# One decoder block on one core: tokens loaded in three transfers, engines started on the weights alone

### What does this kernel compute?

```python
# x: (64, 128, 128) float32, 64 batches of 128 tokens
def _L0_attn_ref(hidden_states, attention_mask, rel_embeddings, Wq, bq, Wk, bk, Wv, bv, Wo, bo, ln_scale, ln_bias):
    q = split_heads(hidden_states @ Wq + bq)          # 16 heads of 8
    k = split_heads(hidden_states @ Wk + bk)
    v = split_heads(hidden_states @ Wv + bv)
    scores = jnp.einsum('bhqd,bhkd->bhqk', q, k) / scale
    pos_k = (rel_embeddings @ Wk + bk).reshape(2 * ATT_SPAN, nH, d)
    pos_k = jnp.transpose(pos_k, (1, 0, 2))
    c2p_att = jnp.einsum('bhqd,hpd->bhqp', q, pos_k)
    ...
    scores = scores + (c2p + p2c) / scale
    probs = jax.nn.softmax(scores, axis=-1)
    ctx = jnp.einsum('bhqk,bhkd->bhqd', probs, v)
    ...
    out = ctx @ Wo + bo + hidden_states
    ...                                               # layer norm
x = _layernorm(x + _L0_attn_ref(x, ...))
x = _layernorm(x + _L0_xattn_ref(x, ctx_768, ...))
x = _layernorm(x + _L0_ffn_ref(x, ...))
```

### What does the change do?

The load of `x` is split in three transfers: blocks 0, 1 and the rest. The first goes behind the set-up's weights; the sync engine waits for it, and then issues the second, `Wo`, the three vectors of the output, and the rest of `x`. TensorE, ScalarE and VectorE wait at the start for the set-up's weights alone; TensorE and VectorE wait for the late list ahead of the loop, GpSimd at the loop's first body. Five fills (the extra rows of `table`, `QN` and `KN`, and `V`) leave the constants that are waited for at the start, and follow GpSimd's copy of the first block, under a semaphore of their own.

```diff
@@ -39,7 +39,7 @@
 TAIL = CHUNKS // 2
 NORM_STEPS = (2, 3, 4, 5, 6, 7, 9)
 C2P_MID, P2C_MID = 47, 17
-CONSTS, TAB, BUILT = 21, 10, 4
+CONSTS, FILLS, TAB, BUILT = 16, 5, 10, 4
 DVE_CHUNKS = tuple((c, 1) for c in range(1, CHUNKS))
 ACT_CHUNKS = tuple((c, f) for c in range(CHUNKS) for f in range(2) if (c, f) not in DVE_CHUNKS)
 EARLY_MAX = range(6, 14)
@@ -212,7 +212,8 @@
         bO = bank("O")
         bM = bank("M")
 
-        loaded, consts = sem("loaded"), sem("consts")
+        loaded, late_in, x_in, consts, filled = (
+            sem(n) for n in ("loaded", "late_in", "x_in", "consts", "filled"))
         tab_ps, tab, built = sem("tab_ps"), sem("tab"), sem("built")
 
         xb, xT_ps, xT_ok, v_ps, vn_ok, v_ok, kd_ok = (
@@ -252,11 +253,13 @@
         loads += [(dr["bk"].rearrange("(g p) -> p g", g=NG), bkS[32 * a:32 * a + 32, :]) for a in range(3)]
         loads += [(dr["bq"].rearrange("(p a) -> p a", a=1), bq[:, :]), (dr["Wq"], Wq[:, :]), (dr["Wv"], Wv[:, :]),
                   (dr["bv"].rearrange("(a n) -> a n", a=1).to_broadcast([P, H]), bv_all[:, :])]
-        late = [(dr["x"].rearrange("b s h -> s b h"), X[:, 0:B, :]), (dr["Wo"], Wo[:, :]),
+        tokens = dr["x"].rearrange("b s h -> s b h")
+        late = [(dr["Wo"], Wo[:, :]),
                 (dr["bo"].rearrange("(a n) -> a n", a=1).to_broadcast([P, H]), bo_all[:, :]),
                 (dr["ln_scale"].rearrange("(a n) -> a n", a=1).to_broadcast([P, H]), scale_all[:, :]),
-                (dr["ln_bias"].rearrange("(a n) -> a n", a=1).to_broadcast([P, H]), bias_all[:, :])]
-        EARLY, LOADS = 16 * len(loads), 16 * (len(loads) + len(late))
+                (dr["ln_bias"].rearrange("(a n) -> a n", a=1).to_broadcast([P, H]), bias_all[:, :]),
+                (tokens[:, 2 * NB:B, :], X[:, 2 * NB:B, :])]
+        EARLY, LATE = 16 * len(loads), 16 * len(late)
 
         @block.sync
         def _(sp):
@@ -278,8 +281,14 @@
                                      src[32 * g:32 * g + 32, :]).then_inc(kn_in.sem, 16)
 
             with nc.allow_non_contiguous_dma(reason="bias columns, once"):
-                for src, dst in loads + late:
+                for src, dst in loads:
                     sp.dma_start(dst, src).then_inc(loaded, 16)
+                for n in range(2):
+                    sp.dma_start(X[:, n * NB:(n + 1) * NB, :], tokens[:, n * NB:(n + 1) * NB, :]).then_inc(x_in, 16)
+                    if n == 0:
+                        sp.wait_ge(x_in, 16)
+                for src, dst in late:
+                    sp.dma_start(dst, src).then_inc(late_in, 16)
             def body(i):
                 stack_queries(i, 1)
                 stack_keys(i, 1)
@@ -348,15 +357,21 @@
             const(pool.memset(low_rows[32:64, :], 1.0))
             const(pool.memset(low_rows[96:128, :], 1.0))
             const(pool.memset(PS, 0.0))
-            const(pool.memset(table[96:128, :, :, :, :], 0.0))
-            const(pool.memset(QN[96:128, :, :, :], 1.0))
-            const(pool.memset(KN[96:128, :, :, :], 1.0))
-            const(pool.memset(V[:, :, :, :], 0.0))
-            const(pool.memset(V[:, :, :, DH:DH + 1], 1.0))
             const(pool.memset(half[:, :], -0.5))
             assert n == CONSTS
-            pool.wait_ge(loaded, LOADS)
+            pool.wait_ge(x_in, 16)
             copy_block(0, 0)
+            pool.wait_ge(xb.sem, 1)
+            pool.memset(table[96:128, :, :, :, :], 0.0).then_inc(filled, 1)
+            pool.wait_ge(filled, 1)
+            pool.memset(QN[96:128, :, :, :], 1.0).then_inc(filled, 1)
+            pool.wait_ge(filled, 2)
+            pool.memset(KN[96:128, :, :, :], 1.0).then_inc(filled, 1)
+            pool.wait_ge(filled, 3)
+            pool.memset(V[:, :, :, :], 0.0).then_inc(filled, 1)
+            pool.wait_ge(filled, 4)
+            pool.memset(V[:, :, :, DH:DH + 1], 1.0).then_inc(filled, 1)
+            pool.wait_ge(filled, FILLS)
             pool.wait_ge(built, BUILT)
             spread_keys(0, 0)
             values_out(0, 0)
@@ -371,6 +386,9 @@
                                    ALU.subtract).then_inc(p_ok.sem, 1)
 
             def body(i, first=False, last=False):
+                if first:
+                    pool.wait_ge(x_in, 32)
+                    pool.wait_ge(late_in, LATE)
                 if not last:
                     copy_block(i, 1)
                 if not first:
@@ -500,7 +518,7 @@
                     .then_inc(w_ps.sem, 1)
 
             pe.wait_ge(consts, CONSTS)
-            pe.wait_ge(loaded, LOADS)
+            pe.wait_ge(loaded, EARLY)
             pe.sem_inc(et_ps.sem, et_ps.credit)
             pe.sem_inc(pv.sem, pv.credit)
             pe.sem_inc(oc_ps.sem, oc_ps.credit)
@@ -524,10 +542,13 @@
                                  table[0:K3, g, kind, :, :], start=True, stop=True)
             last.then_inc(tab_ps, 1)
             pe.wait_ge(built, BUILT)
+            pe.wait_ge(filled, FILLS)
             for n in range(TILES):
                 bucket_tile(0, 0, n)
             for c in range(CHUNKS):
                 position_chunk(0, 0, c)
+            pe.wait_ge(late_in, LATE)
+
             def body(i, last=False):
                 pe.wait_ge(ga_ok.sem, ga_ok.at(i, ga_ok.per))
                 pe.wait_ge(gd_ok.sem, gd_ok.at(i, gd_ok.per))
@@ -625,7 +646,7 @@
                 act.activation(OT[:, b % 2, ::-1], bM[:, b * S:(b + 1) * S], ACT.Copy).then_inc(ot_ok.sem, 1)
 
             act.wait_ge(consts, CONSTS)
-            act.wait_ge(loaded, LOADS)
+            act.wait_ge(loaded, EARLY)
             act.sem_inc(e_ok.sem, e_ok.credit)
             act.sem_inc(et_ok.sem, et_ok.credit)
             act.sem_inc(oc_ok.sem, oc_ok.credit)
@@ -794,7 +815,7 @@
             dve.sem_inc(r_ok.sem, r_ok.credit)
             dve.sem_inc(link_s.sem, link_s.credit)
             dve.wait_ge(consts, CONSTS)
-            dve.wait_ge(loaded, LOADS)
+            dve.wait_ge(loaded, EARLY)
             for a in range(3):
                 last = dve.tensor_copy(WkS[:, :, 32 * a:32 * a + 32], Wk[:, :].rearrange("p (g n) -> p g n", g=NG))
             step(last)
@@ -854,6 +875,7 @@
                 last = dve.tensor_scalar(bh[K3:P, m, :], (bS + bE)[m][K3:P, :], term[K3:P, 2:3], None, ALU.mult)
             last.then_inc(built, 1)
             dve.wait_ge(built, 3)
+            dve.wait_ge(filled, FILLS)
             for m in range(4):
                 kind, g = m // 2, m % 2 * 2
                 last = dve.tensor_tensor(table[K3:P, g:g + 2, kind, :, :].rearrange("p g j n -> p g (j n)"),
@@ -868,6 +890,8 @@
                 split_rows(0, 0, k)
             for c in range(CHUNKS):
                 evacuate(0, 0, c)
+
+            dve.wait_ge(late_in, LATE)
 
             def body(i, first=False, last=False):
                 for u in range(UNITS + TAIL):
```

### What does the profiler show before the change?

One profiled execution on the slowest core, in us unless ns is written; L12 is line 12 of the kernel. 1 busy time (PEld: TensorE's weight loads), 2 busy tenths in 40 slices (PEclk: granted clock), 3 DMA queues, 4 the chain that ended last, 5 costly groups with the idle time before them and its releaser, 6 DMA issues. The chain is left out here.

```text
span 2917.4 us, 64307 instructions
## 1 busy us (share of the span) xinstructions
PE 2411.7 (83%) x18180; PEld 1323.8 (45%) x18199; DVE 2223.2 (76%) x6591; ACT 2293.1 (79%) x4255; POOL 711.4 (24%) x565
## 2 busy tenths in 40 slices
PE   2777777777777724865779999999999999999997
PEld 1555555555555413642434444444444444444443
DVE  3677777777777667777558888888888888888887
ACT  1777777777777635333679999999999999999996
POOL 3334353344334400122411111111111111111114
PEclk7899999999999956988789999999999999999999
DMA  3000000000000010000011121121111211111113
GB/s 76 13 17 17 11 11 12 20 11 11 11 17 15 1 42 1 0 29 0 0 36 53 43 58 43 44 58 43 53 49 43 58 43 45 56 43 56 45 43 87
DMA packets 182540, 96.04 MB, mean 33 GB/s; under 512 B 22539, under 2 KB 179291, under 8 KB 182491
## 3 DMA queue, kind: packets, MB, share of 16 engines
q1 hardware_dynamic: 182491, 95.45, 11.7%
HBM read 78.10 MB, written 4.73 MB: 28 GB/s over the span
## 5 line engine op out<-in xcount | busy, mean ns | idle before, releaser
L1971 DVE TENSOR_TENSOR c_Hl<-c_HF,c_Hh 128x512 f16<-128x512 f32 x1028 | 679.6, 688 | 161.2 <-ACT c_Hh L1858 144.9
L1854 ACT ACTIVATE c_HF<-c_H,c_b 128x512 f32<-128x512 f32 x1028 | 710.6, 691 | 64.4 <-PE c_H L1793 44.4
L1858 ACT ACTIVATE c_Hh<-c_H,c_b 128x512 f16<-128x512 f32 x1028 | 706.1, 687 | 0.0
L1909 POOL TENSOR_TENSOR c_EX<-c_euler,c_D 128x16 f32<-128x16 f32 x65 | 188.6, 2902 | 1195.2 <-DVE c_D L1944 1195.2
L1791 PE MATMUL c_H<-c_Ch,SH 128*128 128x512 f16 x1028 | 390.7, 380 | 0.0
L1792 PE MATMUL c_H<-c_Cl,SH 128*128 128x512 f16 x1028 | 390.6, 380 | 0.0
L1793 PE MATMUL c_H<-c_Ch,SH 128*128 128x512 f16 x1028 | 390.5, 380 | 0.0
L1802 PE MATMUL c_Y<-c_Hh,SH 128*128 128x512 f16 x1024 | 388.1, 379 | 0.1
L1804 PE MATMUL c_Y<-c_Hl,SH 128*128 128x512 f16 x1024 | 388.1, 379 | 0.0
L1803 PE MATMUL c_Y<-c_Hh,SH 128*128 128x512 f16 x1024 | 388.1, 379 | 0.0
L709 DVE CUSTOM_DVE_ANT_0 a_T<-a_S,a_POS 128x128 f32<-128x128 f32 x1024 | 234.9, 285 | 70.0 <-PE a_S L451 63.1
(11 more groups left out here) (296 smaller groups left out, 4382.7 us busy)
## 6 DMA issues: line engine op xcount, KB each, us to landing
c_CWB<-c_rows SPq DMA_DIRECT2D x260, 256.0 KB, 4.1
a_QN<-a_QH SPq DMA_DIRECT2D x128, 32.0 KB, 1.8
a_KN<-a_KH SPq DMA_DIRECT2D x128, 32.0 KB, 1.8
out<-d_O SPq DMA_DIRECT2D x16, 256.0 KB, 2.3
a_QN<-a_QL SPq DMA_DIRECT2D x64, 32.0 KB, 1.9
a_KN<-a_KL SPq DMA_DIRECT2D x64, 32.0 KB, 1.8
CUR<-in_ctx SPq DMA_DIRECT2D x1, 1848.0 KB
c_rows<-c_CWR SPq DMA_DIRECT2D x65, 8.0 KB, 1.4
```

The costliest lines, as they stand in the source:

```text
L1854: act.activation(HF[:, k % 4, :], bH[k % 4][:, :], ACT.Gelu_apprx_tanh, bias=b1[:, g % EXPERTS, f:f + 1], scale=1.0 / WSCALE).then_inc(hf_ ...
L1858: act.activation(Hh[:, g % 2, f, :], bH[k % 4][:, :], ACT.Gelu_apprx_tanh, bias=b1[:, g % EXPERTS, f:f + 1], scale=1.0 / WSCALE).then_inc( ...
L1909: pool.tensor_tensor(EX[:, :, :].rearrange("p t e -> p (t e)"), euler[:, :], D[:, :, :].rearrange("p t e -> p (t e)"), ALU.pow).then_inc(e ...
L1971: dve.tensor_tensor(Hl[:, g % 2, f, :], HF[:, k % 4, :], Hh[:, g % 2, f, :], ALU.subtract)\
```

### How fast was the old version?

| | us |
|---|---|
| median of three runs | 2921.62 |
| lowest, highest | 2919.28, 2922.58 |
| profiled execution, its own time | 2919.2 |
| span of the profiled execution | 2917.4 |
| busy: TensorE matmul | 2411.7 (83%) |
| busy: ScalarE | 2293.1 (79%) |
| busy: VectorE | 2223.2 (76%) |
| busy: GpSimd | 711.4 (24%) |

### Faster or slower?

Change in run time: -0.42%.

| | median us | lowest to highest, runs |
|---|---|---|
| before | 2922.32 | 2919.28 to 2924.58, 8 |
| after | 2909.98 | 2905.9 to 2914.34, 8 |

The ratio after to before is 0.9958, 95% interval 0.9947 to 0.9969: 12.3 us or 0.42% faster, and the interval lies clear of 1. The profiled execution took 2906.36 us, its span is 2904.6 us against 2917.4 us before.

The account below looks back on a forecast made before the run. The set-up chain, held back by the transfer list with the whole of x, was taken to delay the loop. 2921.6 - 16.4 (earlier transposes) + 1 (fills slowing VectorE) = 2906 us, 8 times in 10 between 2901 and 2912 us.

Parts of the forecast that it names:

- The start: Set-up: block 0 lands at about 9.5 us, so TensorE transposes at about 10.3 us instead of 26.76 us, 16.4 us off.
- The set-up after it: Set-up: large fills, now from about 10 to 18 us beside VectorE's small operations, may slow them; 1 us allowed.
- Undiminished to the end: From set-up to kernel end: the loop can't start before the set-up chain, so time gained ahead should reach the end whole.
- The tail of x ahead of the stacking: Rest of x, issued at about 12.5 us, lands at about 27 us, before the stacking transfers at about 30 us.

### Why was the prediction right in direction and some 3 us too large in size?

**The main cause.** The time went down because TensorE got the first block of tokens at 11.21 us instead of 26.76 us. From its transposes the set-up is one chain to the stacking transfers, which lay the first block's queries and keys out for the loop. Before, all four compute engines waited until the list that holds the whole of x had landed, at 25.9 us; now block 0 goes first, and its copy starts at 10.54 us. With the split loads and the new waits alone, and the fills left in their old place, the kernel took 2911.62 us against 2922.67 us, and the stacking transfers went out 12.75 us sooner than before; with the fills moved as well it was 13.35 us sooner. With the new waits but x in one transfer it took 2921.51 us, no difference from before: TensorE's second operation is on the tokens, and its work on the tables, which VectorE's chain needs, is queued behind it. Whether another order on TensorE would gain a part without the split was not tried.

**The start: 16.4 us forecast, 15.55 us measured.** The prediction took block 0 to land at about 9.5 us, by the 3.3 us of a transfer of 64 KB (6.0 and 3.3 make 9.3; the other 0.2 us has no source). It landed about 4.5 us after its issue at 5.86 us, and GpSimd's copy started at 10.54 us, so that the term is 0.85 us too large. Its size of 256 KB does not account for that: block 1, as large, landed 2.8 us after its issue, and the 64 KB transfer issued just ahead of block 0 took 4.3 us (4.8 us before the change). The price was read from a transfer behind x, and applied to one issued in the middle of the list; what in the list makes the difference was not tried.

**The set-up after it: 1 us of loss forecast, 2.2 us measured.** The step named the right two parties, GpSimd's fills and VectorE's small operations, and mis-sized what they do to each other. It allowed for a general slowing. What the trace shows is a full stop for single operations: most of VectorE's operations beside the fills are as long as ever (four tensor_tensor on 96x60 to 96x68 elements, 0.21 to 0.22 us each), and three tensor_scalar operations that read and write SBUF, the main on-chip memory, end only when the running fill ends: 1.37 us instead of 0.23 us for the scaling of Wq, and 1.22 and 1.16 us instead of 0.16 us each for two on 96x4 elements that overlap, so that the pair costs about 1.1 us more. Not held were the four tensor_scalar on 96x64 elements that read TensorE's results (`a_E`) beside the fills of 13.07 and 14.93 us (0.85 us together, as before), and one in SBUF on 128x1 elements (0.21 us, started at 15.12 us). Moving the fills behind the copy in the kernel before, with no token transfer near, gave the same 1.36, 1.22 and 1.16 us; moving two of them out of the way in the changed kernel gave 0.23, 0.16 and 0.16 us back, and the stacking came 2.27 us sooner. The Trainium skill, SBUF — State Buffer, Who interferes with whom, says that VectorE and GpSimd share a pair of ports under an exclusive lock, that a copy, cast or tensor_scalar in a mode with two ports can need it, that a tensor_tensor with both inputs in SBUF contends with GpSimd work that reads and not with work that only writes, and that the later one blocks for the whole instruction. The traces agree: the stalls end within 0.1 us of the fill's end, and the tensor_tensor operations beside a fill, which only writes, are not held. That no transfer takes part, as the same section says, agrees too.

**Undiminished to the end: nearly.** The prediction had the lead reach the end whole. It was 13.35 us at the stacking, 13.6 us at the end of the attention and 12.8 us at the end of the profiled executions; by the medians it is 12.3 us. The 0.8 us lost between the end of the attention and the end of the execution arise in the cross attention, whose stretch varied between 456.1 and 459.7 us over six traces, in kernels that do not differ there. The timed runs are no finer: 21 executions of the kernel before differ by 12.5 us among themselves, and the interval of the ratio stands for 9 to 15.5 us, which holds both the 13.35 us of the trace and the 15.4 us of the forecast. That the forecast was too large is read in the traces.

**The tail of x ahead of the stacking: right, with less room.** It was forecast to be issued at 12.5 us and to land at 27 us, and was issued at 12.98 us and landed at 30.2 us. The 17.3 us that the prediction names would have given 29.8 us and not 27, and seven eighths of them 27.6 us; seven eighths of x took 17.2 us, no less than the whole had taken. The stacking came at 32.60 us. Without the loss to the fills it would have come at about 30.3 us, as it did with two fills moved, at the moment the tail lands.

The sum with the two terms as measured: 2922.3 - 15.55 + 2.2 = 2909.0 us, against 2909.98 us.

### What carries over to other kernels?

When an engine's first need is a small piece of a large load, what counts is when that piece lands; new waits on the load left whole brought nothing here. See first which instruction in each engine's queue needs the large load, since everything behind it waits as well. A GpSimd fill moved off the start is not free where VectorE runs a tensor_scalar from SBUF to SBUF beside it; such an operation may be tiny and still cost the rest of a 1.8 us fill, so put fills where VectorE waits (here GpSimd stood idle for 5.2 us ahead of the copy). Cutting them short was not tried. A gain of 2 us in 2900 us can be read in the trace at the point where it arises, and not in the median of 5 to 10 runs.

### What did the runs show of the hardware that was not expected?

- The time of one and the same kernel goes with TensorE's mean granted clock. In the 21 runs of the kernel before, the two at 0.944 took 2915.4 and 2916.6 us, the six at 0.941 2920.2 to 2923.4 us, the one at 0.937 2927.9 us: 12 us between the ends, as much as the change brings. What makes an execution get more or less of the clock was not tried.
- Three loads of the whole of x landed 17.3, 17.7 and 19.3 us after their issue, and three of seven eighths of it 17.2, 17.3 and 17.5 us after.
- Three copies of 128x128 elements by VectorE took 0.91 us together in the kernel before, where GpSimd's copy of block 0 began 0.04 us after them, and 0.50 us in the kernel after, where it began 0.8 us after them. The chain was no longer for it: TensorE's next matmul on the tables came 0.9 us after the transposes in both.
- The issue of a small transfer behind the large one took 14.5 us on the sync queue before, and 15.11 us with x in one transfer and the new waits; behind 256 KB it took 0.51 us.
